# A four-layer image kernel: mixing stage with two-step weight transfers, and another order of the work at the image turn

## The diff under test

In the mixing stage a weight transfer now brings two steps: runs of two neighbouring rows of frequencies, 1024 instead of 512 bytes. The order of the rows of `xf` is permuted in the constants. The operands of the product change places: the spectrum, laid out by frequency in `xt` by three VectorE instructions (there were two), is the stationary one, the weights are streamed. Spectrum load (`xs`) and output (`ys`) have one buffer each in place of two; `yf` is laid out by image, and each step stores it in four transfers.

```diff
-        wt = sb("wt", [P, 2, C, FP // 2, 2])
-        xs = sb("xs", [P, 2, B, FP // 2, 2])
-        xj = sb("xj", [P, 2, B, FP // 2, 2])
-        ys = sb("ys", [P, 2, B, FP // 2, 2])
-        loaded = [sem("loaded0"), sem("loaded1")]
+        wt = sb("wt", [P, 2, C, 2, FP // 2, 2])
+        xs = sb("xs", [P, B, FP // 2, 2])
+        xt = sb("xt", [P, 2, KW, 3, B])
+        ys = sb("ys", [P, C, FP // 2])
...
         padded = sem("padded")
-        PER = min(BANK // (2 * B), 8)
+        PER = BANK // C
         GROUPS = -(-KW // PER)
...
-            def load(k, odd):
-
+            def load_w(m, odd):
                 for half in range(2):
-                    if above_zero((k - 1) * GROUPS):
-                        sp.wait_ge(mixed[half], (k - 1) * GROUPS)
+                    if above_zero((m - 1) * 2 * GROUPS):
+                        sp.wait_ge(mixed[half], (m - 1) * 2 * GROUPS)
                         sp.nop(nofuse=True)
-                src = weight.rearrange("c o (k two) w r -> two k c o w r", two=2)
+                src = weight.rearrange("c o (m two u) w r -> two m c o u w r", two=2, u=2)
                 for half in range(2):
-                    sp.dma_start(wt[C * half:C * half + C, odd],
-                                 src[half, bass.ds(k, 1)].rearrange("k c o w r -> (k c) o (w r)")
-                                 ).then_inc(loaded[odd], 16)
-                sp.dma_start(xs[:, odd], xf[bass.ds(k, 1)].rearrange("k p b f -> (k p) (b f)")).then_inc(loaded[odd], 16)
-
-            load(0, 0)
-            load(1, 1)
-            with sp.Fori(0, KP // 2 - 1) as t:
+                    sp.dma_start(wt[C * half:C * half + C, odd].rearrange("p o u w r -> p o (u w r)"),
+                                 src[half, bass.ds(m, 1)].rearrange("m c o u w r -> (m c) o (u w r)")
+                                 ).then_inc(w_loaded[odd], 16)
+
+            def load_x(k):
+                if above_zero(k):
+                    sp.wait_ge(turned, k)
+                    sp.nop(nofuse=True)
+                sp.dma_start(xs[:], xf[bass.ds(k, 1)].rearrange("k p b f -> (k p) (b f)")).then_inc(x_loaded, 16)
+
+            load_w(0, 0)
+            load_x(0)
+            load_w(1, 1)
+            for k in range(1, 4):
+                load_x(k)
+            with sp.Fori(0, KP // 4 - 1) as t:
                 for odd in range(2):
-                    load(2 * t + (2 + odd), odd)
+                    load_w(2 * t + (2 + odd), odd)
+                    for u in range(2):
+                        load_x(4 * t + (4 + 2 * odd + u))
...
-            def store(k, odd):
+            def store(m, u):
+                k = 2 * m + u
                 for half in range(2):
                     pool.wait_ge(copied[half], (k + 1) * GROUPS)
                     pool.nop(nofuse=True)
-                pool.dma_start(yf[bass.ds(k, 1)].rearrange("k p b f -> (k p) (b f)"), ys[:, odd]
-                               ).then_inc(stored[odd], 16)
+                for half in range(2):
+                    for r in range(2):
+                        rows = slice(C * half + B * r, C * half + B * r + B)
+                        there = yf[:, r, bass.ds(4 * m + (2 * half + u), 1)]
+                        pool.dma_start(there.rearrange("b k o w -> (b k) (o w)"), ys[rows].rearrange("p o w -> p (o w)")
+                                       ).then_inc(stored, 16)
...
-                if above_zero(8 * (k - odd)):
-                    eng.wait_ge(stored[odd], 8 * (k - odd))
+                if above_zero(64 * k):
...
-                    copy(ys[C * half:C * half + C, odd, :, lo:hi].rearrange("p b w r -> p w b r"),
-                         ps[C * half:C * half + C, 4 * half + g % 4, 0:2 * B * (hi - lo)].rearrange(
-                             "p (w b r) -> p w b r", b=B, r=2)).then_inc(copied[half], 1)
+                    rows = slice(C * half, C * half + 2 * B)
+                    copy(ys[rows, :, lo:hi].rearrange("p o w -> p w o"),
+                         ps[rows, 4 * half + g % 4, 0:C * (hi - lo)].rearrange("p (w o) -> p w o", o=C)
+                         ).then_inc(copied[half], 1)
...
-                dve.wait_ge(loaded[odd], 24 * (k + (2 - odd)))
+                dve.wait_ge(x_loaded, 16 * (k + 1))
                 for half in range(2):
                     if above_zero((k - 1) * GROUPS):
                         dve.wait_ge(mixed[half], (k - 1) * GROUPS)
-                dve.tensor_scalar(xj[:, odd, :, 0:KW, 0], xs[:, odd, :, 0:KW, 1], -1.0, None, ALU.mult)
-                dve.tensor_copy(xj[:, odd, :, 0:KW, 1], xs[:, odd, :, 0:KW, 0]).then_inc(turned, 1)
+                by_freq = xs[:, :, 0:KW].rearrange("p b w r -> p r w b")
+                dve.tensor_scalar(xt[:, odd, :, 0], by_freq[:, 1], -1.0, None, ALU.mult)
+                dve.tensor_copy(xt[:, odd, :, 1], by_freq[:, 0])
+                dve.tensor_copy(xt[:, odd, :, 2], by_freq[:, 1]).then_inc(turned, 1)
...
                     for f in range(lo, hi):
-                        at = 2 * B * (f - lo)
-                        for r, src in ((0, xs), (1, xj)):
+                        at = C * (f - lo)
+                        for r in range(2):
                             for half in range(2):
                                 rows = slice(C * half, C * half + C)
-                                ins = pe.matmul(ps[rows, 4 * half + g % 4, at:at + 2 * B], wt[rows, odd, :, f, r],
-                                                src[rows, odd, :, f], start=(f == lo and r == 0),
+                                ins = pe.matmul(ps[C * half:C * half + 2 * B, 4 * half + g % 4, at:at + C],
+                                                xt[rows, u, f, 1 - r:3 - r].rearrange("p r b -> p (r b)"),
+                                                wt[rows, odd, :, u, f, r], start=(f == lo and r == 0),
                                                 stop=(f == hi - 1 and r == 1), skip_group_check=True)
                                 if f == hi - 1 and r == 1:
                                     ins.then_inc(mixed[half], 1)
-            body(0, 0)
-            body(1, 1)
-            with pe.Fori(1, KP // 2) as t:
+            def step(t):
                 for odd in range(2):
-                    body(2 * t + odd, odd)
+                    for u in range(2):
+                        body(2 * t + odd, odd, u)
+
+            step(0)
+            with pe.Fori(1, KP // 4) as t:
+                step(t)
```

```diff
             pool.memset(to["wst"][:], 0.0).then_inc(cleared, 1)
+            pool.wait_ge(loaded, 16 * len(LOADS))
+            pool.nop(nofuse=True)
+            shape = [P, WS - SPREAD_DVE, P]
+            for t in range(25):
+                there = to["spread"][:, SPREAD_DVE:WS]
+                here = there if t == 0 else term[:]
+                pool.tensor_tensor(here, taps[:, t].unsqueeze(1).to_broadcast(shape),
+                                   stencil[:, SPREAD_DVE:WS, t].unsqueeze(2).to_broadcast(shape), ALU.mult).then_inc(pool_at, 1)
+                if t:
+                    pool.wait_ge(pool_at, 2 * t)
+                    pool.nop(nofuse=True)
+                    pool.tensor_tensor(there, term[:], there, ALU.add).then_inc(pool_at, 1)
+                pool.wait_ge(pool_at, 2 * t + 1)
+                pool.nop(nofuse=True)
 
         @block.scalar
         def _(act):
...
+                act.wait_ge(turned, ky + 2)
+                for q in range(2):
+                    ins = act.activation(place(0, ky, q), turned_taps(ky), ACT.Copy)
+                ins.then_inc(high_put, 1)
 
         @block.tensor
         def _(pe):
...
             for ky in range(7):
-                dve.wait_ge(turned, ky + 2)
-                got = ps[0:C, 3 * (ky % 2):3 * (ky % 2) + 3].rearrange("c b x -> c (b x)")[:, 0:TAPS * C].rearrange(
-                    "c (k o) -> c k o", k=TAPS)
+                dve.wait_ge(high_put, ky + 1)
                 for q in range(2):
-                    pr, rp = divmod(ky + q, 2)
-                    high = to["wst"][C * rp:C * rp + C, 0, pr, :, q]
-                    dve.tensor_copy(high, got).then_inc(dve_at, 1)
-                    dve.wait_ge(dve_at, done.next())
-                    ins = dve.tensor_tensor(to["wst"][C * rp:C * rp + C, 1, pr, :, q], got, high, ALU.subtract)
+                    ins = dve.tensor_tensor(place(1, ky, q), turned_taps(ky), place(0, ky, q), ALU.subtract)
                 ins.then_inc(split, 1)
             for t in range(25):
-                for d in range(WS):
+                for d in range(SPREAD_DVE):
```

```diff
-FIRST_ORDER = sorted(ORDER, key=lambda o: o[0] < NP - 1 and o[1] >= 3 * PRODUCTS[o[0]][2] or 2 * (o[0] == NP - 1))
+FIRST_ORDER = sorted(ORDER, key=lambda o: 2 if o[0] >= 3 else o[1] >= 3 * PRODUCTS[o[0]][2])
...
-                src = yf[:, :, bass.ds(n, 1)].rearrange("k (kp o) b f -> (k kp) o (b f)", kp=2)
-                sp.dma_start(ys[0:KH], src).then_inc(s.ys_in, 16)
-
```

(141 more changed lines are left out.)

59 lines of the change are left out of this document (33 added, 26 removed).

## What the kernel has to compute

```python
x = x + _L0_conv_ref(_gn(x), L0_conv_weight, L0_conv_alpha)       # sign(x), 3x3 ternary convolution
x = x + _L1_conv_ref(_gn(x), L1_conv_weight)                      # rfft2, mix channels by frequency, irfft2
x = x + _L2_conv_ref(_gn(x), L2_conv_weight, L2_conv_bias)        # 7x7 convolution
x = x + _L3_conv_ref(_gn(x), L3_conv_qkv_w, ...)                  # attention in windows of 8x8

# in _L1_conv_ref, complex weights of 64 x 64 channels x 56 rows x 57 columns used here:
out_ft = jnp.einsum('bchw,cohw->bohw', xt, w)
```

## Where the time went without the edit

| what | before |
|---|---|
| median of 3 runs | 11767.94 us (11765.45 to 11776.15) |
| profiled execution | 11769.75 us |
| its span | 11767.7 us |
| PE busy | 10317.4 us (88%) |
| DVE busy | 7890.7 us (67%) |
| ACT busy | 5969.8 us (51%) |
| POOL busy | 3941.8 us (33%) |
| bytes moved by DMA | 947.34 MB |

### One profiled run, no edit

The page is one execution under the profiler, slowest core; times in us unless marked ns, Lnnn a source line. Parts: engine busy times, 40 slices in busy tenths (PEclk is TensorE's granted clock), DMA queues, the critical chain, the costliest instruction groups (busy, mean ns, idle before and its releaser), DMA issues.

```text
span 11767.7 us, 292004 instructions
## 1 busy us (share of the span) xinstructions
PE 10317.4 (88%) x120871; PEld 9151.4 (78%) x120871; DVE 7890.7 (67%) x13708; ACT 5969.8 (51%) x7016; POOL 3941.8 (33%) x3304
## 2 busy tenths in 40 slices
PE   7989978874999889999999999999889999999996
PEld 5777777774888878888888888888778888888885
DVE  7777722115677777777777777777677777777775
ACT  4666621112555555555555555555555555555553
POOL 0000000002444444444444444444444444444442
PEclk9999988886999999999999999999999999999996
DMA  8999999982111121111111111111121111111100
GB/s 206 239 241 241 245 210 233 235 214 53 28 39 36 44 45 36 36 37 37 39 36 39 36 39 37 39 39 36 42 46 37 36 36 38 36 39 38 37 22 17
DMA packets 1001966, 947.34 MB, mean 81 GB/s; under 512 B 592800, under 2 KB 937872, under 8 KB 980944
## 3 DMA queue, kind: packets, MB, share of 16 engines
q1 hardware_dynamic: 972048, 708.59, 28.4%
q0 software_dynamic: 28608, 220.21, 5.0%
HBM read 605.77 MB, written 322.96 MB: 79 GB/s over the span
## 4 chain that ended last, share of the span: by engine, by line
PE 38%; DVE 17%; ACT 7%; issue 7%; POOL 5%; DMA 1%; SPq 0%; DVEq 0%; POOLq 0%; ACTq 0%
PE c_ps L1029 24%; PE c_ps L1100 3%; POOL c_cube L1740 3%; PE c_ps L1178 3%; PE c_ps L1113 2%; PE c_ps L1165 2%; DVE c_v L1542 2%; ACT c_xp L1286 2%; DVE c_xp L1506 2%; DVE c_bn L1486 2%; DVE c_s L1605 2%; DVE c_xr L1524 2%; ACT c_sq L1349 1%; ACT c_xp L1226 1%; DVE c_qt L1580 1%
## 5 line engine op out<-in xcount | busy, mean ns | idle before, releaser
L1029 PE MATMUL c_ps<-c_xp,c_wst 128*128 128x224 f16 x45696 | 4911.4, 265 | 154.8 <-DVE c_xp L1506 154.8
L1029 PEld LDWEIGHTS c_ps<-c_xp,c_wst 128*128 128x128 f16 x45696 | 4366.7, 98 | 634.9 <-issue 415.6
L1715 POOL TENSOR_TENSOR c_xr<-c_sm,c_xr 128x448 f32<-128x448 f32 x448 | 704.0, 1572 | 2217.0 <-DVE c_xr L1524 2216.9
L1740 POOL TENSOR_TENSOR c_cube<-c_sq,c_qk 128x896 f32<-128x896 f32 x448 | 928.3, 2093 | 1194.3 <-ACT c_sq L1340 1194.3
L1317 ACT ACTIVATE c_qt<-c_ps 128x896 f32<-128x896 f32 x224 | 205.8, 919 | 2042.1 <-PE c_ps L1121 2042.1
L1275 ACT ACTIVATE c_tn<-c_xr,c_nrm 64x448 f32<-64x448 f32 (+1 forms) x832 | 956.0, 1153 | 57.0 <-DVE c_xp L1506 27.0
L1100 PE MATMUL c_ps<-c_wqkv,c_xn 64*128 64x192 f32 x6272 | 791.2, 367 | 200.5 <-DVE c_v L1542 193.0
L619 PE MATMUL b_ps<-b_xs,b_wt 64*64 64x64 f32 x6384 | 774.2, 294 | 207.0 <-DVE b_xj L595 160.8
L1286 ACT ACTIVATE c_xp<-c_tn 128x1080 f16<-128x1080 f32 (+1 forms) x544 | 572.2, 1063 | 737.4 <-DVE c_tn L1499 733.6
L1506 DVE TENSOR_TENSOR c_xp<-c_tn,c_xp 128x1080 f16<-128x1080 f32 (+1 forms) x544 | 664.1, 1230 | 271.7 <-ACT c_xp L1286 270.7
L1100 PEld LDWEIGHTS c_ps<-c_wqkv,c_xn 64*128 64x128 f32 x6272 | 516.3, 195 | 384.5 <-DVE c_v L1542 287.2
(11 more groups left out here) (158 smaller groups left out, 17750.2 us busy)
## 6 DMA issues: line engine op xcount, KB each, us to landing
b_wt<-in_L_conv_weight SPq DMA_DIRECT2D x56, 2048.0 KB, 21.8
a_xc<-in_x SPq DMA_DIRECT2D x64, 1568.0 KB, 21.4
x<-a_x1s POOLq DMA_DIRECT2D x64, 1568.0 KB, 12.1
a_xh<-x SPq DMA_DIRECT2D x64, 1568.0 KB
c_xr<-x SPq DMA_DIRECT2D x224, 448.0 KB, 4.0
out<-c_xr SPq DMA_DIRECT2D x448, 224.0 KB, 3.1
b_xs<-xf SPq DMA_DIRECT2D x28, 2048.0 KB, 24.5
yf<-b_ys POOLq DMA_DIRECT2D x28, 2048.0 KB, 12.1
```

What stands on the lines that cost most here:

```text
L1029: ins = pe.matmul(sums(c, p), wst[:, ws, pr, FIRST_TAP[p] + k].rearrange("p q o -> p (q o)"), xp[:, xs, PLANE[kind] + f, row:row + CROWS, ...
L1715: pool.tensor_tensor(here, apart(sm[:, half]).unsqueeze(1).to_broadcast([P, 2, CROWS, QW]), here, ALU.add).then_inc(s.added, 1)
L1740: pool.tensor_tensor(cube[:, :, k].rearrange("p q r c -> p r q c"), sq[:, :, :, k], qk[:, :, :, k], ALU.mult).then_inc(done, 1)
```

## Measured

Run time stayed within half a per cent, down by 0.24%.

| what | before | after |
|---|---|---|
| median of 11 runs | 11762.65 us (11752.25 to 11776.50) | 11736.32 us (11728.09 to 11745.18) |
| ratio to before, 95% interval | | 0.9976 [0.9968, 0.9984] |
| span of the profiled execution | 11767.7 us | 11729.5 us |

The change takes some 26 us off (38 us between the two profiled spans), where the prediction had 114. Where the 38 us come from is read by subtracting start times of the same event in both traces: the first weight load of the mixing stage, the first instructions of the preparation and of the last part, and the first and last statistics of the images. A store that GpSimd issues closes the mixing stage, so its length runs to the clearing of the convolution's weights that follows.

A forecast was written before the change was run, and what follows sets the result against it. The mixing stage was taken as bound by transfers, meeting TensorE near 29 us a step. Mixing 155 + preparation 28 + first image 16 - image turn 85 = 114 us less: 11655 us, range 11545 to 11765.

The forecast's parts named there:

- Weights in longer runs: Mixing stage: runs of 1024 bytes cut the weights' time by nearly a third, transfers 28 us a step from 37.
- a longer first load: Start of the mixing stage: a longer first load, allowed for in the stage's fall of some 155 us.
- the way to slower: Mixing stage gains only 50 us as copies and loads wait on single buffers, turns lose 5 us each: 11830 us; slower 0.09.
- A single output buffer: Mixing stage: its store, median 12 us, must land before the next copies; adds 2 us a step to some 29.
- Preparation: Last stretch of weight preparation, VectorE alone at work: 75 of 200 products go to GpSimd, about 28 us less.
- First image: The first image's load of mixed planes, 24.64 us, has half the bytes in long runs: 16 us less.
- Image turn: TensorE starts some 4 us sooner, but ScalarE's high part, padding, squares and cubes come 3 us later: 31 turns, 85 us lost.

The follow-up runs named there:

- the other run of the changed stage: The changed kernel with the image turn's order put back to that of before; its mixing stage took 1066 us, the kernel 11744.06 us.

## Afterwards

### Why the prediction was wrong in the main step

The main cause: the mixing stage, which was to bring nearly all of the gain, did not become shorter. Its weights are written by transfers of 64 partitions each, and such a transfer came at 206 GB/s in runs of 512 bytes and at 212 GB/s in runs of 1024 bytes. With the same bytes in the same runs spread over 128 partitions they came at 306 GB/s, the stage fell from 1080 to 916 us and the kernel took 11567 us, 0.9820 of before. The whole change took 11736, 0.9976.

**Weights in longer runs, -155 us predicted, +40 measured.** The step read the weights' share of the transfers as a cost per packet, which a doubled run would cut by a third. This is the step that failed. With the runs put back to 512 bytes the stage took 1108 us, so doubling them was worth some 28 us, or 42 against the other run of the changed stage (two runs of the very same stage took 1080 and 1066). The stores whose rate the step took as its measure go in packets of 16 KB and also span 128 partitions, so their rate could not tell the two apart. Nor could the start of the stage in the trace of before: weights at about 205 GB/s, and in the middle the spectrum's load, in packets of 16 KB over 128 partitions, at 344 to 475 on the same queue. Only the run that changed the partitions alone decides it. A high busy share of the DMA engines told of neither.

The Trainium skill, SBUF — State Buffer, section "Door 1: The DMA port swizzle (why `[64,N]` ≈ `[32,N]`)", states that partitions 0 to 63 reach 8 of 16 ports, with an asymptote near 218 GB/s, and 128 partitions all 16. The traces agree: 206 and 212 GB/s against 306. That the ports are the reason is not shown by a run, as none wrote another choice of 64 partitions. The Trainium skill, DMA: Bandwidth & Descriptors, section "Latency and other measured facts", reports for copies between HBM tensors 164 GB/s at a row pitch of 2 MiB per partition and 207 at 512 KiB. Such a pitch (neighbouring partitions read 2 MB apart here) was the strongest rival for the cause, and the measurement decides against it: with neighbouring partitions reading 32 KB apart the stage took 1080.5 us for 1080.2.

**Why it even grew.** The first product waited 58.0 us for its first loads, 31.2 before, because 8.39 MB of weights for two steps now stand ahead of it: 27 of the 40 us. The prediction had some 13 us for a longer first load (28 steps at 31 us for 37, less its 155). Another 12 us lie behind the last product, 22.2 us before the stage ends for 10.5: the last store goes out in four transfers, and GpSimd, which closes the stage, stood idle 18.51 us ahead of the clearing that follows, 8.86 before. The stores had landed 11.1 us after the first was issued, 6.5 before; what holds GpSimd for the rest is not shown.

```profile
2638.15 14.60 POOL L717 MEMSET c_wst<- 128x17408 f16 x1 [8.86 <-POOLq L499]
2680.34 14.60 POOL L755 MEMSET c_wst<- 128x17408 f16 x1 [18.51 <-POOLq L500]
```

From the first product to the last it took 1000.0 us, 998.4 before: the steps themselves stayed as they were. In them the loads wait for each other: a load into the single spectrum buffer waits on SyncE for VectorE's turn, and the next weights stand behind it. With the spectrum loads on GpSimd's queue the stage took 999 us, 81 less. With 128 partitions that move brought only 5 us (911 for 916), so the shared queue costs much only while the weights come slowly. Loads behind each other in one queue were not in the prediction. It named waits on single buffers, but only as the way to slower, and still with a gain of 50 us from the stage.

**A single output buffer, +2 us a step predicted.** The size was off. With weights over 128 partitions, with the spectrum in either queue, steps took 30.9 to 31.1 us, and TensorE needs 25.7. ScalarE waited for stores some 450 us in 27 steps. How much of the 5 us a second buffer would give back was not tried. That these steps come near the predicted 31 us is luck: the products were put some 3 us too high and what is added to them some 3 us too low.

**Preparation, -28 us predicted, -18 measured.** The direction was right. The products moved to GpSimd were priced at 0.367 us, the mean of a stretch that also held the casts of 1.28 us. They took 0.278 us (192 in 53.36 us), so 75 of them are 21 us, and the summing on VectorE fell by only 15.7 us, since its remaining 120 took 0.305 us each. The first few, beside GpSimd, which ended 3.4 us after they began, started up to 1.1 us apart. The 115 behind its end still took 0.287 us each: the start of one follows that of the last by 0.26 us, but by 0.38 us where the wait behind a round of slices stands, and a round now has five of them where it had eight. Two terms were left out: the weights' high parts made by ScalarE shortened the stretch ahead by 11 us, and VectorE's copies and products at the start took 9.4 us longer while GpSimd worked. The timelines of before and after have

```profile
2666.80 4.43 DVE L773 COPY w_parts<-w_conv_w 64x448 f32<-64x448 f32 x9
2708.65 10.97 DVE L831 COPY w_parts<-w_conv_w 64x448 f32<-64x448 f32 x9
```

for the same nine copies. GpSimd was idle during the first and at work on the sums during the second. The Trainium skill, SBUF — State Buffer, section "Who interferes with whom", states that VectorE and GpSimd share a pair of ports, and that an instruction which takes the pair, as a VectorE copy can, holds it to its end. The trace agrees, with 1.22 us a copy for 0.49.

**First image, -16 us predicted, -17 measured.** The load of the mixed planes took 11.76 us on the chain, 24.64 before: the mechanism was right, and it gave 12.9 of the 16 us. The rest comes from what the prediction didn't count, above all half of the clearing of their buffer (3.46 us for 6.88), less 1.4 us more for clearing the third padded buffer. That the total met the forecast is in part luck.

**Image turn, +85 us predicted (31 turns).** ScalarE's high part of the fourth row group was to come 3 us later, as the difference ahead of it stands behind the last projection and the relu. It came 1.0 us later in the turn read, since TensorE, which started 3.6 us sooner, also finished the fourth projection sooner: VectorE took it 18.4 us after the statistics, 23.4 before. What was left, 0.7 us at the key-value products, was given back at once: these products took 1.78 us for 2.74 and 16 convolution matmuls 1.73 for 3.17, because the granted clock there was 1.00 (2.4 GHz), and 0.56 and 0.50 (down to 1.2 GHz) before. In after the low clock lay earlier, 0.70 from 5528 to 5534 and 0.60 from there to 5538. In that time TensorE first waited 5.65 us for GpSimd's cubes anyway, and the key-value products behind it waited for VectorE. The mean over images 3 to 31 says the same: statistics to first convolution 3.58 us less, from there to the key-value products 4.81 more, to the next such products 1.06 less, together +0.2 us a turn. With the turn's order put back the kernel took 11744 us, 0.9982 [0.9972, 0.9992], not to be told from the change. So the step missed by the whole 85 us.

**What the prediction left out.** The images lost 46 us between the first and the last statistics. With the old order of the turn the last part still gained 47 us over before, 16 of them ahead of the first statistics. The other 31, about 1 us an image, therefore don't come from the turn. They are as large as the scatter between runs in which the last part has the same code, 8932 to 8962 us, but all six of these lie 33 to 63 us below the one profiled execution of before, 8995. In the means over images 3 to 31 the stretch from the last key-value products to the inverse transform is 1.07 us shorter, and the two stages of the transform some 0.3 us each. Whether this is the planes' layout, the third padded buffer or where the code lies stays open.

### What to carry to other kernels

When a load is the bound, compare its rate where it runs alone with that of other transfers, and ask in what else they differ before blaming the size of its packets: here the faster ones had longer packets and also more partitions. A run that changes one of the two alone decides; here the number of partitions a transfer writes did, and the length of its runs hardly at all. A second step in one transfer halves the issues but nearly doubled the wait for the first product (58.0 us for 31.2), and a load that waits for a buffer holds every load behind it in its queue. A delay on one engine's chain at a turn is not added to the time before it is known what the engines behind it waited for and at what clock they then ran.

### What the runs showed of the hardware

- The DMA rows showed busy tenths of 9 while 64-partition transfers moved 206 to 212 GB/s, and 8 or 9 while a 128-partition load moved 344 to 475. The share of the engines' time is no measure of what is still to be had.
- The turn of the spectrum, 1824 elements per partition, took 1.76 us an instruction with its values laid out by frequency, and 1.14 us in the former layout. The copies of the output took 954 ns on ScalarE for 548 before; each element is now written in strides of its own, where before pairs lay side by side.
- At the end of the image loop TensorE stood idle in the image read with no releaser in the trace: twice before, 2.30 and 2.37 us, once after, 2.65 us (the timelines near 5740 us of both). What it waited for is not shown.
